# Image 1's closing stages as one program per engine

## The chip, the cores and the metric

One core of a Trainium2 chip runs the whole kernel. The metric is device microseconds of one execution, from the first instruction to the last; the number quoted for a kernel is the median of several executions. Everything is float32, or the rounded 32-bit form (`F32R`) where a value is split into a high and a low part.

## The reference

Two images of 128 channels and 64x64 pixels pass through two halves. The first is a set of deformable convolutions, the second a spectral filter over the 4096 positions taken as tokens.

```python
x1 .. x4 = branch(x, ...)            # deformable 1x1, 1x1, 3x3, 7x7: gather, blend, contract, group norm, relu
x5 = relu(group_norm(conv2d(mean(x), pool_w)))
out = relu(group_norm(conv2d(concat(x1..x5), fuse_w)))     # "fusion"
t = x + out                                                # "sum", as (2, 4096, 128) tokens
u = layernorm(t)                                           # "tokens"
ar = sum_i shift(u, i) @ Mu[i]                             # "mixtures"
U_plus, U_minus = causal FFT convolutions of u with 16 filters
spec = einsum(U_plus, s, Mpp) + einsum(U_minus, s, Mpm)    # "spectral filter"
result = t + spec + ar                                     # "output"
```

The four sets of mixture matrices are combined with weights from a softmax before use; one of them is the selected one (`hot`). The FFT is done as small discrete transforms over 128 blocks of 16 token pairs.

## The kernel before

Nearly all of the time, up to about 4943 us, is `stage_branches`: GpSimd gathers rows of the image with indirect DMAs, VectorE and ScalarE blend them, TensorE contracts them, for both images. While image 1 is in that stage, image 0's fusion, sum, tokens, mixtures and spectral filter ride along as side work, and its spectral result is in DRAM (`y2_dram`) when the stage ends. What is left then is image 1's own chain, written as six stages, each in its own `nc.Block()`: a block gives every engine a stretch of program, and no engine enters the next block before all engines, and every DMA that the block waits for, are done.

- `stage_fuse` (L1795 to L1870): SP loads eight groups of branch results (`yin`, 2 MB each, four buffers), ScalarE applies scale and relu (L1843), TensorE sums eight matmuls per group (L1822), ScalarE copies to `fu` (L1836), VectorE measures it; a group norm yields the scale `fa` and bias `fb` (last VectorE step L1707). GpSimd loads `fw`, `mus` and, when the relus are done, `mh` and `ml` (the spectral mixture matrices).
- `stage_sum` (L1887 to L1906): SP loads eight chunks of x, ScalarE makes relu(fu) in four buffers (L1894), VectorE adds (L1903) into `accum` [128, 2, 16, 128], where the second axis is the parity of the token.
- `stage_tokens` (L1958 to L2085): loads `fwd` and `fwd_edge`, then eight chunks: TensorE transposes (L2021), VectorE measures and normalises (L2058 to L2071), TensorE transposes back (L2030) and applies the discrete transform (L2035), ScalarE rounds to `hi` (L1998), VectorE makes `lo` (L2080), and SP stores six pieces a chunk to `spec_dram` (L1964). ScalarE's rounding of chunk n waits for the stores of chunk n-2. An edge term closes the stage (L2040, L2085, L1970).
- `stage_mixtures` (L2103, L2133): eight regions of 24 matmuls, added to `accum` by VectorE and stored to `t_dram`.
- `stage_spectral`: 16 passes of 8 frequencies. SP loads tiles `tt` of `kern_dram` (L2186), GpSimd loads `ut` from `spec_dram` (L2197). TensorE convolves 16 slots into four banks (L2279); ScalarE rounds each to `vh` (L2212), VectorE makes `vl` (L2263) and frees the bank; then two mixes of 48 matmuls each (L2302), interleaved with the next convolutions. Each pass is turned (L2286) and stored to `y2_dram` (L2226). A semaphore `gate` is incremented before each of ScalarE's copies and never waited for.
- `stage_output`: loads `inv`, makes `reach` on VectorE (L2378, L2382), loads four buffers of spectral results `yd` (L2356) and of `t_dram` (L2371), and for each of eight parts (four for image 0, then four for image 1) runs 32 matmuls (L2405), one VectorE add into `ob` (L2393), and at the end of each image two stores of 1 MB (L2361).

Each engine runs its instructions in written order; SP, ScalarE and GpSimd each have a queue of DMA requests.

Of the kernel before, what the change touches and what calls it, by code (L numbers as in the profile page):

```python
# [7 lines left out]
HW = H * W  # L8
# [1760 lines left out]
def stage_fuse(nc, b, y_dram, xpart, ystats, pool_w, fuse_w, gp, gf, blk16, blk8, eps5, fu, fa, fb,  # L1769
               mus_dram, m_dram, mus, mh, ml, mus_loaded, m_loaded):  # L1770

    ctx = ExitStack()
    with ctx:
        sb = lambda name, shape, dt=F32: ctx.enter_context(nc.sbuf_tensor(name, shape, dt))
        sem = lambda name: ctx.enter_context(nc.semaphore(name))
        YR = 4
        yin = [sb(f"yin{h}", [128, 2 * NBR, CH]) for h in range(YR)]
        pw = sb("pw", [C, O])
        fw = sb("fw", [128, NFC, C])
        small = sb("f_small", [128, 176])  # L1780
        ps_s = ctx.enter_context(nc.psum_tensor("ps_s", [128, 64], F32))
        ps_f = [ctx.enter_context(nc.psum_tensor(f"ps_f{h}", [C, CH], F32)) for h in range(YR)]
        f = Fusion(nc, sem, Carve(small[:, :]), ps_s[:, :], b, xpart, ystats, pw, fw, gp, gf, blk16[:, :], blk8[:, :],
                   eps5[:, 0:1], fa, fb)
        pw_loaded = sem("pw_loaded")
        fw_loaded = sem("fw_loaded")
        y_loaded = [sem(f"y_loaded{h}") for h in range(YR)]
        z_ready = sem("z_ready")
        fused = sem("fused")
        fu_ready = sem("fu_ready")  # L1790
        block = ctx.enter_context(nc.Block())

        @block.gpsimd
        def _(pool):
            pool.dma_start(fw[:], fuse_w).then_inc(fw_loaded, 16)  # L1795
            pool.dma_start(flat(mus[:]), mus_dram).then_inc(mus_loaded, 16)
            pool.wait_ge(z_ready, GI)
            for i, t in ((0, mh), (1, ml)):
                pool.dma_start(flat(t[:]).bitcast(F32), m_dram[i].rearrange("c s k e -> c (s k e)")).then_inc(m_loaded, 16)

        @block.sync
        def _(sp):
            sp.dma_start(pw[:], pool_w).then_inc(pw_loaded, 16)
# [4 lines left out]
        @block.tensor  # L1808
        def _(pe):
            pe.sem_inc(fused, YR)  # L1810
            pe.wait_ge(pw_loaded, 16)
            f.pe_pool(pe)
            f.pe_groups(pe)
            pe.wait_ge(fw_loaded, 16)
            f.pe_bias(pe)
            for g in range(GI):
                h = g % YR
                pe.wait_ge(z_ready, g + 1)
                if g >= YR:
                    pe.wait_ge(fu_ready, g - YR + 1)  # L1820
                for n in range(2 * NBR):
                    last = nc.tensor.matmul(ps_f[h][:, :], fw[:, n, :], yin[h][:, n, :],  # L1822
                                            start=(n == 0), stop=(n == 2 * NBR - 1))
                last.then_inc(fused, 1)
            f.pe_out_groups(pe)

        @block.scalar
        def _(act):
            f.act_root(act)
            act.wait_ge(f.ab_ready, 1)  # L1830

            def copy_out(g):
                act.wait_ge(fused, g + 1 + YR)
                if g == 0:
                    act.wait_ge(f.b5_ready, 1)
                nc.scalar.activation(fu[:, g * CH:g * CH + CH], ps_f[g % YR][:, :], ACT.Identity, bias=f.bias5)\  # L1836
                    .then_inc(fu_ready, 1)

            for g in range(GI):
                h = g % YR  # L1840
                act.wait_ge(y_loaded[h], 16 * (g // YR) + 16)
                for n in range(2 * NBR):
                    last = nc.scalar.activation(yin[h][:, n, :], yin[h][:, n, :], ACT.Relu, bias=f.yb[:, n:n + 1],  # L1843
                                                scale=f.ya[:, n:n + 1])
                last.then_inc(z_ready, 1)
                if g:
                    copy_out(g - 1)
            copy_out(GI - 1)
            f.act_out_root(act)

        @block.vector
        def _(dve):
            f.dve_means(dve)
            f.dve_moments(dve)
            f.dve_variance(dve)
            f.dve_affine(dve)
            f.dve_bias(dve)
            for g in range(GI):
                dve.wait_ge(fu_ready, g + 1)
                f.dve_measure(dve, g, fu)  # L1860
            f.dve_out_means(dve)
            f.dve_out_variance(dve)
            f.dve_out_affine(dve)
            dve.wait_ge(f.affine_ready, 1)


def stage_sum(nc, gate, x, b, fu, fa, fb, accum):

    ctx = ExitStack()
    with ctx:  # L1870
        sb = lambda name, shape, dt=F32: ctx.enter_context(nc.sbuf_tensor(name, shape, dt))
        sem = lambda name: ctx.enter_context(nc.semaphore(name))
        NBUF = 4
        xg = [sb(f"t_xg{h}", [C, CH]) for h in range(NBUF)]
        rb = [sb(f"t_rb{h}", [C, CH]) for h in range(NBUF)]
        x_loaded = [sem(f"tx_loaded{h}") for h in range(NBUF)]
        relu_ready = sem("relu_ready")
        t_added = sem("t_added")
        block = ctx.enter_context(nc.Block())
        NC = CH // (2 * S)  # L1880

        @block.sync
        def _(sp):
            for k in range(GI):
                if k >= NBUF:
                    sp.wait_ge(t_added, k - NBUF + 1)
                sp.dma_start(xg[k % NBUF][:, :], x[b, :, k * CH:k * CH + CH]).then_inc(x_loaded[k % NBUF], 16)  # L1887

        @block.scalar
        def _(act):  # L1890
            for k in range(GI):
                if k >= NBUF:
                    act.wait_ge(t_added, k - NBUF + 1)
                nc.scalar.activation(rb[k % NBUF][:, :], fu[:, k * CH:k * CH + CH], ACT.Relu, bias=fb, scale=fa)\  # L1894
                    .then_inc(relu_ready, 1)

        @block.vector
        def _(dve):
            by_block = lambda t: t[:, :].rearrange("c (n s p) -> c p s n", s=S, p=2)
            for k in range(GI):  # L1900
                dve.wait_ge(x_loaded[k % NBUF], 16 * (k // NBUF) + 16)
                dve.wait_ge(relu_ready, k + 1)
                nc.vector.tensor_tensor(accum[:, :, :, k * NC:k * NC + NC], by_block(rb[k % NBUF]),  # L1903
                                        by_block(xg[k % NBUF]), ALU.add).then_inc(t_added, 1)
            dve.wait_ge(t_added, GI)


def bins(spec_dram, b, half, h, s, n):
    return spec_dram[b * NF + 64 * half:b * NF + 64 * half + 64, h, :, s:s + n, :].rearrange("f r s d -> f r (s d)")


def stage_tokens(nc, b, ident, eps5, accum, uT, dft, dft_edge, spec_dram):

    ctx = ExitStack()
    with ctx:
        sb = lambda name, shape, dt=F32: ctx.enter_context(nc.sbuf_tensor(name, shape, dt))
        sem = lambda name: ctx.enter_context(nc.semaphore(name))
        un = [sb(f"un{h}", [NB, 4, C]) for h in range(2)]
        stats = [sb(f"t_stats{h}", [NB, 4, 6]) for h in range(2)]
        mv = [sb(f"t_mv{h}", [NB, 4, 2]) for h in range(2)]  # L1920
        sd = [sb(f"t_sd{h}", [NB, 4]) for h in range(2)]
        rs = [sb(f"t_rs{h}", [NB, 4]) for h in range(2)]
        fwd = sb("fwd", [NB, 2, 128])
        fwd_edge = sb("fwd_edge", [NB, 2, 128])
        hi = [sb(f"spec_hi{h}", [128, 2, CH], F32R) for h in range(2)]
        lo = [sb(f"spec_lo{h}", [128, 2, CH], F32R) for h in range(2)]
        ehi = sb("edge_hi", [128, 2, C], F32R)
        elo = sb("edge_lo", [128, 2, C], F32R)
        ps_x = [ctx.enter_context(nc.psum_tensor(f"ps_tx{h}", [NB, 4, C], F32)) for h in range(2)]
        ps_n = ctx.enter_context(nc.psum_tensor("ps_tn", [C, 4, NB], F32))  # L1930
        ps_d = [ctx.enter_context(nc.psum_tensor(f"ps_td{h}", [128, 2, CH], F32)) for h in range(2)]
        ps_e = ctx.enter_context(nc.psum_tensor("ps_te", [128, 2, C], F32))
        params = sem("t_params")
        t_turned = sem("t_turned")
        var_ready = sem("tvar_ready")
# [635 lines left out]
```

## Time and profile before

| | us |
|---|---|
| median of 3 runs | 5713.5 (5709.75 to 5720.35) |
| the profiled execution's own time | 5709.75 |
| span of its profile, first to last instruction | 5708.0 |
| TensorE busy in the span | 4676.5 (82%) |
| mean DMA rate | 260 GB/s |
| end of `stage_branches`' last copy to the end of the span | about 765 |

The span is read as one chain of stages. A share of busy time over the whole span says little, since the branch stage has another limit than the closing ones. So the tables by stretch come first: in each, who is busy, at which granted TensorE clock (1.00 is 2.4 GHz, 0.50 is 1.2 GHz) and how busy the 16 DMA engines are. In the timeline rows the bracket tells how long the engine had been idle and what released it.

### The profile page before, as it was taken

How to read it: one execution, taken by the hardware profiler on the slowest of the kernel's cores; microseconds unless marked ns; L12 is line 12 of the kernel's file. 1: busy time of each engine (PE TensorE's matmuls, PEld its weight loads, DVE VectorE, ACT ScalarE, POOL GpSimd, SP SyncE). 2: the span in 40 equal slices, each digit the busy share in tenths (PEclk: the TensorE clock that was granted, in tenths of full speed). 3: DMA queues.
4: the chain of work that ended last, by engine and by line, in shares of the span. 5: the costliest groups of instructions: out<-in, count | busy, mean ns of one | idle time of the engine just before them, and what ended most of it. 6: DMA issues, size and time to landing. Idle time of an engine off the chain costs nothing. (4 is left out here: it accounts for less than half of the span.)

```text
span 5708.0 us, 76983 instructions
## 1 busy us (share of the span) xinstructions
PE 4676.5 (82%) x19952; PEld 3090.4 (54%) x19952; DVE 3957.2 (69%) x13968; ACT 2667.3 (47%) x6459; POOL 3819.4 (67%) x4127
## 2 busy tenths in 40 slices
PE   6888888888888887666766678888888888569998
PEld 6666666566656665222333345555555555246776
DVE  4777777777887777666667766666666666436664
ACT  2444444444444444334544445555555555335663
POOL 4777777777777777777777777777777777302221
PEclk9999999999999999779998899999999999789999
DMA  6888888889888878788988999999999998655555
GB/s 207 256 270 250 261 259 262 259 256 310 292 301 251 262 239 266 236 259 268 306 270 286 297 304 297 294 298 285 305 287 305 287 301 263 228 185 159 151 144 187
DMA packets 663166, 1484.39 MB, mean 260 GB/s; under 512 B 104695, under 2 KB 285178, under 8 KB 661242
## 3 DMA queue, kind: packets, MB, share of 16 engines
q0 software_dynamic: 318816, 1031.83, 58.4%
q1 hardware_dynamic: 263946, 307.29, 17.5%
q10 hardware_dynamic: 80016, 140.86, 7.5%
q8 instruction: 151, 2.47, 0.2%
q14 instruction: 237, 1.94, 0.1%
HBM read 1366.36 MB, written 113.21 MB: 259 GB/s over the span
## 5 line engine op out<-in xcount | busy, mean ns | idle before, releaser
L842 POOL DMA_INDIRECT G<-table,om x3840 | 3665.0, 954 | 1200.3 <-issue 1141.4
L1140 DVE SCALAR_TENSOR_TENSOR ps_a<-G,omw,ps_a 128x128 f32<-128x128 f32 x7680 | 2077.3, 350 | 1258.9 <-ACT ps_a L874 1240.3
L1436 PE MATMUL ps_y<-sT,RR 128*128 128x512 f32 x3840 | 2005.0, 649 | 20.0 <-issue 10.5
L874 ACT ACTIVATE ps_a<-G,om 128x128 f32<-128x128 f32 x3840 | 1192.3, 356 | 1316.6 <-DVE acc L1140 941.9
L1420 PE MATMUL ps_t<-ident,acc 128*128 128x128 f32 x3840 | 654.2, 295 | 869.7 <-DVE acc L1140 840.0
L1420 PEld LDWEIGHTS ps_t<-ident,acc 128*128 128x128 f32 x3840 | 428.9, 145 | 1294.9 <-DVE acc L1140 1272.0
L882 ACT ACTIVATE sT<-ps_t 128x512 f32<-128x512 f32 x960 | 572.2, 596 | 1183.9 <-PE ps_y L1436 1183.2
L1140 DVE SCALAR_TENSOR_TENSOR acc<-G,omw,ps_a 128x128 f32<-128x128 f32 x3840 | 1071.6, 341 | 0.0
L1436 PEld LDWEIGHTS ps_y<-sT,RR 128*128 128x128 f32 x3840 | 716.0, 207 | 555.7 <-issue 554.6
L1408 PEld LDWEIGHTS ps_shared<-wom,arena 128*128 128x128 f32 x2940 | 418.1, 192 | 99.4 <-issue 99.4
L1408 PEld LDWEIGHTS ps_c<-wom,arena 128*128 128x128 f32 x2940 | 415.4, 191 | 102.0 <-issue 102.0
L2263 DVE TENSOR_TENSOR vl<-ps_v,vh 128x512 fp32r<-128x512 f32 x512 | 329.1, 685 | 172.5 <-ACT vh L2212 172.4
L1408 PE MATMUL ps_shared<-wom,arena 128*128 128x147 f32 (+1 forms) x2940 | 424.8, 296 | 0.0
L1408 PE MATMUL ps_c<-wom,arena 128*128 128x147 f32 (+1 forms) x2940 | 421.6, 294 | 0.0
L2197 POOL DMA_DIRECT2D ut<-spec_dram x256 | 131.3, 513 | 427.2 <-PE ps_v L2279 308.1
L2212 ACT ACTIVATE vh<-ps_v 128x512 fp32r<-128x512 f32 x512 | 289.9, 596 | 192.6 <-PE ps_v L2279 180.4
L1541 PE MATMUL ps_shared<-arena 128*128 128x256 f32 x1024 | 264.3, 380 | 0.0
L1541 PE MATMUL ps_turn<-arena 128*128 128x256 f32 x1024 | 263.4, 380 | 0.0
L1541 PEld LDWEIGHTS ps_shared<-arena 128*128 128x128 f32 x1024 | 196.0, 191 | 62.1 <-issue 33.7
L1541 PEld LDWEIGHTS ps_turn<-arena 128*128 128x128 f32 x1024 | 195.6, 191 | 62.1 <-issue 34.2
L2302 PE MATMUL ps_yf<-vh,mh 128*128 128x512 f32 x512 | 207.2, 405 | 0.0
L2302 PE MATMUL ps_yf<-vh,ml 128*128 128x512 f32 x512 | 206.1, 403 | 0.0
(283 smaller groups left out, 3224.9 us busy)
## 6 DMA issues: line engine op xcount, KB each, us to landing
RR<-in_regw ACTq DMA_DIRECT2D x480, 256.0 KB, 4.6
G<-table,om POOLq DMA_INDIRECT x3840
tt_first<-kern_dram SPq DMA_DIRECT2D x256, 192.0 KB, 6.7
tt<-kern_dram SPq DMA_DIRECT2D x256, 192.0 KB, 3.3
y_dram<-yb SPq DMA_DIRECT2D x64, 512.0 KB, 7.3
arena<-y_dram SPq DMA_DIRECT2D x64, 256.0 KB, 4.8
yin<-y_dram SPq DMA_DIRECT2D x8, 2048.0 KB, 14.1
spec_dram<-arena SPq DMA_DIRECT2D x48, 256.0 KB, 4.7
```

Of the source, the lines that this page charges most:

```text
L842: pool.indirect_dma_start(G[k % RING][:, j, :], None, tables[g // GI], bass.IndirectOffsetOnAxis(ap=om[g % 2][:, j, 0, k:k + 1].bitcast(I3 ...
L874: last = nc.scalar.activation(ps_a[:, j, :], G[k % RING][:, j, 0:C], ACT.Copy, scale=om[g % 2][:, j, 1, k:k + 1])
L882: nc.scalar.activation(sT[n % 2][:, :], ps_t[:, :], ACT.Copy).then_inc(copied, 1)
L1140: ins = nc.vector.scalar_tensor_tensor(out, G[k % RING][:, j, c * C:(c + 1) * C], omw[g % 2][:, 3 * j + c - 1, k:k + 1], ps_a[:, j, :], AL ...
L1408: last = nc.tensor.matmul(out[:, :, 0:columns(tap)], win[:, kx, row:row + 2, :].rearrange("c y x -> c (y x)"), wom[:, tap, :, 0:columns(ta ...
L1420: last = nc.tensor.transpose(ps_t[:, 128 * j:128 * j + 128], acc[n % 3][:, j, :], ident[:, :])
L1436: last = nc.tensor.matmul(ps_y[:, half, :], taps[:, 128 * half:128 * half + 128], sT[n % 2][:, :], start=(k == t0), stop=(k == ends[br] - 1))
L1541: last = nc.tensor.matmul(y_ps[h % 2][:, 0:2 * C], m_first[:, c, k, :], V[u % 2][:, :, k, :], start=(c == 0 and k == 0), stop=(c == 1 and ...
L2197: pool.dma_start(ut[j][:, lo:lo + n, :].rearrange("p a d -> p (a d)").bitcast(F32), src[bass.ds(i * FG + j, 1), :, :, :] .rearrange("f s h ...
L2212: nc.scalar.activation(vh[c][:, n, :, :], spread(ps_v[n % BANKS]), ACT.Copy).then_inc(v_high, 1)
L2263: nc.vector.tensor_tensor(vl[c][:, n, :, :], spread(ps_v[n % BANKS]), vh[c][:, n, :, :].bitcast(F32), ALU.subtract).then_inc(v_low, 1)
L2302: last = nc.tensor.matmul(ps_y[q][:, :], m[:, c, k, :], v[c][:, :, k, :], start=(c == 0 and k == 0 and n == 0), stop=(c == 1 and k == KF - ...
```

## The change

The six stages become one function, `stage_close`, with one block. All semaphores and most buffers are allocated once; buffers that are used at different times share memory (`early`, `final`). Each engine's work follows in the old order, with waits on the semaphores of the data in place of the ends of blocks. In detail:

- sum: the relu is done in place in `fu`; x is loaded into a free `yin` buffer as soon as group 4 has been fused; the eight adds become sixteen of half the size, all of parity 0 first, so that the transposes of parity 0 wait for eight of them only.
- tokens: `fwd` and `fwd_edge` are requested on GpSimd's queue at the start; of the six stores of a chunk SP issues three and GpSimd three.
- mixtures: TensorE goes on to them after the last transform, without waiting for the stores.
- spectral: the tiles of the first half pass are requested right after fusion; `ut` when the spectrum is stored. The first pass is taken out of the loops of SP and VectorE. `gate` is gone.
- output: `inv` and `reach` are made during fusion. `yd` and the `t_dram` pieces of image 0 are requested once the next to last mix is done, into memory that it has freed. Image 1's `yd` are requested part by part, three DMAs instead of two. The add of a part is two of half the size.

```diff
+        with ExitStack() as first:
+            yin = [early(f"yin{h}", [128, 2 * NBR, CH]) for h in range(3)]
...
+        with ExitStack() as final:
+            yd = [end(f"yd{c}", [128, 2, PS, C]) for c in range(PARTS)]
+            oacc = [end(f"o_acc{c}", [C, PS, NB]) for c in range(PARTS)]
+            ob = {outs[-1]: end("ob_last", [C, HW])}
+            end("under_second_half", [C, 2 * SLOTS * KF * 2 * S])
+            ob[outs[0]] = end("ob_first", [C, HW]) if len(outs) > 1 else ob[outs[-1]]
...
+        def store_spectrum(q, half):
+            for n in range(NCH):
+                p, s = chunks[n]
+                q.wait_ge(lo_ready, n + 1)
+                for h, t, _ in SPECTRA:
+                    q.dma_start(bins(spec_dram, b, half, h, (S + 1) * p + 4 * s, 4),
+                                t[n % 2][:, half, :].bitcast(F32)).then_inc(spec_stored[n % 2][half], 16)
+            q.wait_ge(elo_ready, 1)
...
         @block.sync
         def _(sp):
...
+            sp.wait_ge(fused, YR + 5)
+            for k in range(GI):
+                sp.dma_start(yin[0][:, k, :], x[b, :, k * CH:k * CH + CH]).then_inc(x_loaded[k], 16)
+            sp.wait_ge(fused, YR + GI)
+            sp.wait_ge(f.b5_ready, 1)
+            for j in range(FG):
+                load_tile(0, 0, j)
+            store_spectrum(sp, 0)
+            for p in range(2):
+                sp.wait_ge(m_added, QS * (p + 1))
+                sp.dma_start(t_dram[:, 2 * b + p, :], accum[:, p, :, :].rearrange("c s n -> c (s n)")).then_inc(t_stored, 16)
+            with sp.Fori(0, NI - 1) as i:
+                for j in range(FG):
+                    load_tile(i, 1, j)
+                for j in range(FG):
+                    load_tile(i + 1, 0, j)
...
+            sp.wait_ge(mixed, SECOND_LAST_MIXED)
+            sp.wait_ge(t_stored, 32)
...
+            for n, (o, c) in enumerate(parts[:PARTS]):
...
+                load_part(n, 0, 128)
+                load_part(n, 128, 256 - 2 * FG)
+                if o != b:
+                    load_part(n, 256 - 2 * FG, 256)
+            sp.wait_ge(y_stored, ALL_STORED)
+            for n, (o, c) in enumerate(parts):
...
+                if n >= PARTS:
+                    sp.wait_ge(inverted, 2 * (n - PARTS + 1))
...
         @block.gpsimd
...
+            pool.dma_start(fw[:], fuse_w).then_inc(fw_loaded, 16)
+            pool.dma_start(flat(mus[:]), mus_dram).then_inc(mus_loaded, 16)
+            pool.dma_start(fwd[:], dft.rearrange("n (h m) -> n h m", h=2)).then_inc(dft_loaded, 16)
+            pool.dma_start(fwd_edge[:], dft_edge.rearrange("n (h m) -> n h m", h=2)).then_inc(dft_loaded, 16)
+            pool.dma_start(inv[:], idft).then_inc(inv_loaded, 16)
...
+            store_spectrum(pool, 1)
+            wait_spectrum(pool)
...
         @block.scalar
...
+            for k in range(GI):
+                v = fu[:, k * CH:k * CH + CH]
+                nc.scalar.activation(v, v, ACT.Relu, bias=fb1, scale=fa1).then_inc(relu_ready, 1)
...
-                act.sem_inc(gate, 1)
...
         @block.vector
...
+            for p in range(2):
+                for k in range(GI):
+                    if p == 0:
+                        dve.wait_ge(x_loaded[k], 16)
+                        dve.wait_ge(relu_ready, k + 1)
+                    nc.vector.tensor_tensor(accum[:, p, :, k * NC:k * NC + NC], ...).then_inc(t_added, 1)
...
         @block.tensor
...
+            transform(NCH - 1)
+            pe.wait_ge(mus_loaded, 16)
+            pe.wait_ge(edge_zeroed, 1)
+            pe.wait_ge(uT_ready, NCH)
+            for n, (p, q) in enumerate(chunks):
+                if n == 3:
+                    pe.wait_ge(elo_ready, 1)
...
             pe.wait_ge(m_loaded, 32)
+            pe.wait_ge(lo_ready, NCH)
+            pe.wait_ge(m_added, NCH)
...
```

## Rows read from the trace of the kernel before

**Rows 1.** Busy time by stretch, after the branch stage; columns in the first line.

```profile
core 0: us, PE busy (x) PEld busy (x) DVE busy (x) ACT busy (x) POOL busy (x), PEclk, DMA share, GB/s
4955.80:4968.80 13.00, 2.64 (x10) 2.35 (x10) 5.07 (x28) 0.30 (x2) 1.17 (x2) 0.50 0.90 323
5038.20:5052.70 14.50, 0.00 (x0) 0.00 (x0) 8.46 (x8) 6.18 (x8) 0.10 (x1) 0.50 0.52 163
5052.70:5093.10 40.40, 28.68 (x100) 15.89 (x100) 30.69 (x118) 13.95 (x32) 0.00 (x0) 0.81 0.63 238
5093.10:5105.74 12.64, 0.00 (x0) 0.03 (x1) 1.62 (x3) 1.36 (x3) 0.00 (x0) 0.58 0.73 270
5105.74:5112.44 6.70, 6.70 (x27) 6.20 (x27) 0.00 (x1) 0.00 (x0) 0.00 (x0) 0.52 0.00 0
5112.44:5136.26 23.82, 23.10 (x168) 21.66 (x166) 5.49 (x8) 0.00 (x0) 0.00 (x0) 1.00 0.11 45
5145.53:5161.15 15.62, 10.18 (x17) 4.49 (x18) 10.21 (x16) 8.67 (x16) 5.13 (x10) 0.50 0.97 233
5161.15:5166.70 5.55, 5.55 (x15) 4.29 (x13) 2.67 (x4) 2.28 (x4) 1.71 (x4) 0.50 0.27 78
5166.70:5639.79 473.09, 473.09 (x2031) 378.00 (x2030) 316.18 (x492) 294.01 (x522) 121.35 (x237) 1.00 0.53 145
5639.79:5651.31 11.52, 11.52 (x49) 8.84 (x47) 0.00 (x0) 0.00 (x0) 0.00 (x0) 1.00 0.00 0
5651.31:5668.27 16.96, 0.66 (x6) 0.45 (x5) 1.65 (x5) 1.19 (x2) 0.00 (x0) 0.61 0.69 248
5668.27:5673.88 5.61, 5.61 (x34) 5.61 (x35) 0.00 (x0) 0.00 (x0) 0.00 (x0) 0.67 1.01 409
5673.88:5699.38 25.50, 25.24 (x224) 24.86 (x222) 13.72 (x8) 0.00 (x0) 0.00 (x0) 1.00 0.90 338
```

**Rows 2.** The chain that ended last: start us, us, what.

```profile
5657.33 10.80 DMA yd<-y_dram
...
5685.17 10.29 DMA yd<-y_dram
...
5699.38 1.88 DVE ob L2393
```

**Rows 3.** Timeline around the sum, VectorE and ScalarE: start us, us, instruction, idle before.

```profile
5036.47 0.16 DVE L1707 TENSOR_TENSOR fb<-gf,fb 128x1 f32<-128x1 f32 x1
5041.10 8.60 DVE L1903 TENSOR_TENSOR accum<-t_rb,t_xg 128x512 f32<-128x512 f32 x8 [4.47 <-DMA t_xg<-in_x]
5053.86 0.89 DVE L2058 BATCH_NORM_STATS2 t_stats<-ps_tx 128x6 f32<-128x128 f32 x4 [4.17 <-PE ps_tx L2021]
...
5038.19 2.93 ACT L1894 ACTIVATE t_rb<-fu,fb,fa 128x512 f32<-128x512 f32 x4 [2.34 <-PEq L1773]
```

**Rows 4.** Timeline, the end of the tokens and the mixtures, TensorE and VectorE.

```profile
5092.48 0.61 PE L2040 MATMUL ps_te<-un,fwd_edge 128*128 128x128 f32 x4
...
5096.09 0.41 DVE L2085 TENSOR_TENSOR edge_lo<-ps_te,edge_hi 128x256 fp32r<-128x256 f32 x1
...
5115.74 0.69 DVE L2133 TENSOR_TENSOR accum<-accum,ps_m 128x512 f32<-128x512 f32 x1 [2.62 <-PE ps_m L2103]
```

**Rows 5.** Waits, 5052 to 5162: us in total, times, longest.

```profile
PE ps_v L2279 <- DMA ut<-spec_dram: 13.5, 6, 10.0
...
ACT spec_hi L1998 <- DMA spec_dram<-spec_lo: 3.0, 2, 2.0
```

**Rows 6.** DMA issues, 5060 to 5162: KB each, median us to landing.

```profile
spec_dram<-spec_lo SPq DMA_DIRECT2D x16, 256.0 KB, 2.8
...
ut<-spec_dram POOLq DMA_DIRECT2D x8, 96.0 KB, 5.3
```

**Rows 7.** Timeline of the first convolutions, VectorE.

```profile
5153.23 2.48 DVE L2263 TENSOR_TENSOR vl<-ps_v,vh 128x512 fp32r<-128x512 f32 x4 [0.65 <-ACT vh L2212]
```

**Rows 8.** The page's costliest groups: GpSimd's requests for `ut`.

```profile
L2197 POOL DMA_DIRECT2D ut<-spec_dram x256 | 131.3, 513 | 427.2 <-PE ps_v L2279 308.1
```

More of the change, by code:

```diff
@@ L1790, in stage_fuse @@
         fu_ready = sem("fu_ready")
[L1791 to L1799, printed above, removed]
+        x_loaded = [sem(f"tx_loaded{k}") for k in range(GI)]
@@ new lines, in stage_close @@
+        inverted = sem("inverted")
+        out_added = sem("out_added")
+        o_stored = sem("o_stored")
+        work = ExitStack()
+        block = work.enter_context(nc.Block())
+        SPECTRA = ((0, hi, ehi), (1, hi, ehi), (2, lo, elo))
+        SRC = ((0, 2), (1, 0))
+        QROW = 2 * 2 * S * KF
+        y2_tiles = y2_dram[b * NF:(b + 1) * NF].rearrange("(i t f) p r s e -> i t (f p r s) e", t=4, f=2)
+        parts = [(o, c) for o in outs for c in range(PARTS)]
+        PC = PARTS // 2
@@ L2095 @@
-SEGMENTS = ((0, 16, 0), (16, 32, 1), (32, 64, 2), (64, 128, 3))
-def mix_tokens(nc, out, mus, uT, p, q, segments):
-    for lo, hi, seg in segments:
-        for lag in range(3):
-            src, shift = (p - lag) % 2, (p - lag) // 2
-            s0 = 1 + 4 * q + shift
-            last = nc.tensor.matmul(out[:, :, lo:hi], mus[:, lag, seg, :], uT[:, src, s0:s0 + 4, lo:hi],
-                                    start=(lo == 0 and lag == 0), stop=(lag == 2), skip_group_check=True)
-    return last
@@ L2258, in _ @@
             dve.sem_inc(v_low, BANKS)
-            with dve.Fori(0, NI) as i:
+            f.dve_means(dve)
+            f.dve_moments(dve)
+            f.dve_variance(dve)
+            f.dve_affine(dve)
+            f.dve_bias(dve)
+            so = Steps(dve, out_step)
+            dve.wait_ge(inv_loaded, 16)
+            so.then(nc.vector.memset(reach[:], 0.0))
+            for i in range(SEG):
+                n = NB >> i
+                ins = nc.vector.scalar_tensor_tensor(reach[:, :, 0:n], inv[:, :, 0:n], hot[:, i:i + 1],
+                                                     reach[:, :, 0:n], ALU.mult, ALU.add)
+                if i < SEG - 1:
+                    so.then(ins)
+                else:
+                    ins.then_inc(inv_ready, 1)
@@ new lines, in split @@
+            def split(n):
+                p, q = chunks[n]
+                h = n % 2
+                dve.wait_ge(hi_ready, n + 1)
+                for half in range(2):
+                    last = nc.vector.tensor_tensor(lo[h][:, half, :], ps_d[h][half][:, :],
+                                                   hi[h][:, half, :].bitcast(F32), ALU.subtract)
+                last.then_inc(lo_ready, 1)
+                if p == 1 and q == QS - 1:
+                    dve.wait_ge(ehi_ready, 1)
+                    nc.vector.tensor_tensor(elo[:, :, :], ps_e[:, :, :], ehi[:, :, :].bitcast(F32),
+                                            ALU.subtract).then_inc(elo_ready, 1)
```

747 lines of the change are left out of this document (327 added, 420 removed).

## The prediction

> **What bounds the kernel now.** I read the busy time by stretch first, over the last 765 us only, since the change touches nothing before it. The longest stretch is the spectral loop: TensorE is busy in all 473.09 us of it at granted clock 1.00, that is 2.4 GHz, and the DMA engines are half idle [rows 1]. The change leaves the loop's matmuls and their order as they are, so no time can come out of it. What can go is what lies around it. Four stretches show TensorE with little or nothing to do: 14.50 us at the sum, 12.64 us between the last transform and the mixtures, 15.62 us of first convolutions with TensorE at 1.2 GHz and the DMA engines 97% busy, and 16.96 us between the last mix and the output [rows 1]. The chain that ended last confirms the final one: TensorE there waits 10.80 us for a load of `yd` that was requested only when the spectral block had ended [rows 2]. The timelines then give the limits of each gap by engine, and the waits name who ended it.
>
> **The change, part by part.** I follow one chain, from fusion to the last store, and ask at each stage how much earlier its end comes. All durations are those of the profiled execution.
>
> *Fusion, +0.5 us.* ScalarE's relus set this stage before and after. What is new at its start is 0.38 MB on GpSimd's queue (`fwd`, `fwd_edge`, `inv`) while `fw`, `mus` and the first `yin` are coming in at 323 GB/s [rows 1]. If all of it went ahead of the first `yin`, it would cost 0.38 / 0.323 = 1.2 us, and if all went behind, nothing; I take 0.5. `reach` on VectorE hides while VectorE waits for the first fused group (it is busy 5.07 of the 13 us before [rows 1], with the small steps of the norm); it costs nothing there, and its own 1.65 us (VectorE between mix and output [rows 1]) if `inv` came so late that this cover was gone.
>
> *Sum, -5.5 us.* Before, the last step of the group norm ends at 5036.47 + 0.16 = 5036.63, and the first measurement of tokens starts at 5053.86: 17.2 us [rows 3]. In it lie two ends of blocks, the load of x (VectorE idle until it lands, 4.47 us), eight adds of 8.60 us together, and the load of `fwd`. Afterwards x and `fwd` lie ready. Four relus take 2.93 us [rows 3], so one follows another after some 0.71 us and lasts 0.81: the eighth ends after 7 x 0.71 + 0.81 = 5.8 us. The half adds of parity 0 keep up with them. A half add isn't in the trace. Its cost lies between half of 1.075 us and the whole; the nearest rows are two VectorE adds with one PSUM source, 0.41 us at 256 elements and 0.69 at 512 [rows 4], a ratio of 0.6, so I take 0.65. Then 0.65 for the last half add of parity 0 and 8 x 0.65 = 5.2 for parity 1, which VectorE does before it can measure: 5.8 + 0.65 + 5.2 + 0.1 = 11.7, against 17.2. With half adds of 1.075 us the stage would be 0.9 us longer than before, with 0.54 6.5 us shorter. The transposes of parity 0 hide beside the parity 1 adds.
>
> *Tokens, 0 us.* The stage is paced by VectorE, busy 30.69 of 40.40 us [rows 1], and its instructions stay. Two waits of ScalarE for stores add up to 3.0 us [rows 5]; the longer of them falls on the last chunk, where it no longer matters, since TensorE goes on without it. The stores are now half on SP's queue and half on GpSimd's. This adds a thing that the trace of before doesn't show: 256 KB stores on GpSimd's queue. On SP such a store lands in 2.8 us, and GpSimd's 96 KB loads landed in 5.3 us, next to full DMA engines [rows 6]. Behind GpSimd's wait for `lo_ready` nothing else is queued until the `ut` loads; whoever waits for its stores is ScalarE, two chunks later. Two chunk periods of 40.40 / 8 = 5.05 us, less some 3.5 for the chunk's own transform, rounding and splitting, leave about 6.5 us for three issues (3 x 0.51 [rows 8]) and a landing, so 5 us of landing are free. At 5.3 every second chunk is 0.3 us late, three times: +1. At SP's 2.8 a little of the 3.0 comes back: -1. I take 0.
>
> *Mixtures, -12.65 and -3.4 us.* TensorE's last transform ends at 5092.48 + 0.61 = 5093.09 [rows 4]; the first mixture matmul came at 5105.74, after the remaining stores had been issued and had landed. Now it follows at once. `uT` is complete by then. The third region's wait for `elo_ready` is met by VectorE's step at 5096.09 [rows 4], before TensorE gets there. Moreover, the first region took 6.70 us at 1.2 GHz, while VectorE's adds show 0.69 + 2.62 = 3.3 us for each later one at 2.4 GHz [rows 1, 4]. The gap of 12.64 us is where the clock fell to 0.58. Without it, TensorE comes out of a stretch at 0.81 that ended at full clock, so I take 3.3 for the first region too, a gain of 3.4; 0 if the clock falls all the same.
>
> *First convolutions, -13.3 us.* Before, the last mixture add ended at 5136.26 and the first mix began at 5161.15: 24.9 us, of which TensorE waited 13.5 for `ut` [rows 5]. The two are now apart: even if the last stores land no earlier than before, at 5105.7, GpSimd needs 16 x 0.513 = 8.2 us to request `ut` [rows 8] and 5.3 to land the last [rows 6], so all of it is there at 5119.2, counted from the old transforms. The mixtures end at 5093.1 + 8 x 3.3 = 5119.5 on that count, and the tiles `tt` were requested long before. So the ring of four banks sets the pace: 10.18 / 17 = 0.60 for the first convolution, 8.67 / 16 = 0.54 for its rounding, 10.21 / 16 = 0.64 for its split [rows 1] and 0.5 of handovers, 2.3 us, and fifteen more behind VectorE, which does four in 2.48 us [rows 7]: 15 x 0.62 = 9.3. Sum 11.6 instead of 24.9. The bound above is the old ramp, 15.62 us [rows 1], which would leave -9.3. The clock at the start of the loop I leave as before, 5.55 us at 1.2 GHz [rows 1], since the ramp has TensorE waiting between slots as it had; if it stays at 2.4 GHz, another 2.8 us go.
>
> *Loop, 0 us.* TensorE is never idle in it, so neither `gate` nor the changed loops of SP and VectorE are seen.
>
> *Output, -15.5, -2.0, +0.7 and -0.9 us.* Image 0's `yd` is requested when the next to last mix ends, 11.52 us before the last one does [rows 1]. With copies and transposes after it (0.66 on TensorE, 1.19 for two copies on ScalarE [rows 1]), TensorE is ready 11.5 + 1.5 = 13.0 us after the request. Before, the first part landed 10.80 us after its last request [rows 2], with the same loads behind it. Three requests are put at 0.51 each, GpSimd's row [rows 8] for want of one of SP; that makes 12.3, just hidden. So TensorE starts 1.5 us after the last mix and not 16.96 after it: -15.5, with at worst +3 if the loads of ScalarE's queue hold them up more than before. As TensorE has hardly stopped, the first part runs at 2.4 GHz: 25.50 / 7 = 3.6 us, not 5.61 [rows 1]: -2.0. Image 1's parts are requested when the buffer four parts before is free, 4 x 3.6 - 3 x 0.51 = 12.9 us before they are needed, and the last landing was 10.29 us [rows 2]; but the first of them also waits for the last pass's store, and DMA engines were 90% busy in this stretch [rows 1]. I put +0.7 for that, between 0 and 3. The last add is half as large, 1.0 us for 1.88 [rows 2]: -0.9. The last 2 MB of stores stay.
>
> **The sum**: 0.5 - 5.5 + 0 - 12.65 - 3.4 - 13.3 - 15.5 - 2.0 + 0.7 - 0.9 = -52.0 us. On the profiled execution's 5709.75 us this is 5657.7; that execution is the lowest of the three, and 3.75 below their median. On the median of 5713.5 it is 5661.5, which is my forecast.
>
> **The rivals.** *GpSimd's stores are starved.* In the tokens stage VectorE is busy 76% of the time [rows 1]. If GpSimd could set up transfers only while VectorE is idle, three issues of 0.51 us would take 1.54 / 0.24 = 6.4 us, and with a landing of 5.3 against the 6.5 us of room the stores would be 5.2 us late for every second chunk, three times: +16, giving 5677. Against it: in the loop GpSimd issued 256 such DMAs at 0.513 us each beside a VectorE that was busy for 316 of 473 us [rows 1, 8]. By the Trainium skill, page "SBUF — State Buffer", section "SBUF: two separate sides", a DMA from GpSimd's queue has its descriptors written by GpSimd, which a VectorE operation in a two-port mode locks out. The rows agree with no lock for adds that read PSUM. Chance 0.06.
>
> *The ramp isn't shortened.* If the 15.6 us are the ring's and not the loads', and the output loads land late as well, the bounds give +4 and +3 and the time is 5668.5. For it: VectorE and ScalarE were both busy in more than half of the ramp [rows 1]. Chance 0.12.
>
> *Slower: the loop runs at the lower clock.* TensorE came to 2.4 GHz after 5.55 us of unbroken mixes [rows 1]. If the loop had gaps, from tiles that land too late or copies that lag, and stayed at 1.2 GHz, a pass of 128 matmuls of 11.52 / 48 = 0.24 us would take up to twice as long, as the first region of the mixtures did (6.70 for 3.3), 30.7 us more. From 1.7 of the 16 passes on, the gain is gone; with four of them the time is 5784. Against it: the DMA engines are 53% busy there [rows 1], and nothing in the loop waits for a load. Chance 0.03, of which 0.01 with so few passes that it ends within 0.2%.
>
> *The change doesn't do what it says.* If a shared buffer kept `yd` and `ut` waiting as long as before, the 13.3, 15.5 and 2.0 us would stay, and the time would be 5692; if the other waits came back as well, 5713. Against it: the waits of the new code name events that come early on the chain above, such as the next to last mix. Chance 0.04, of which 0.02 within 0.2%.
>
> **How the numbers follow.** My forecast, with a range of its own of 5652 to 5672, has 0.75. The lower end of the whole range takes off the clock's 2.8, 1 each of half adds and tokens, 1.2 of fusion and the output, and the 3.75 by which the profiled execution lies below the median: 5651.8; for the 10.6 that three executions of one kernel spread over I go to 5648. The upper end takes in the starved stores and most of the ramp's bound: 5680. A measurement of this kernel can tell 0.2%, 11.4 us, from no change. Faster by more than that 0.95, within it 0.03, slower 0.02.
>
> **What would show it.** In the profile after: x landed and VectorE's first token measurement about 11.7 us after the group norm; half adds of 0.65; the mixtures' first matmul within 1 us of the edge transform at clock 1.00; no wait for `ut` in the first convolutions and a ramp of 11 to 12 us; a loop of 473 us plus its start as before; output matmuls 1.5 us after the last mix, and no wait for `yd` above 1 us. ScalarE waiting for the stores of GpSimd's half, or clocks of 0.5 at the mixtures or the output, would make it wrong.

## The result, and the profile after

The median fell from 5714.3 us (5709.75 to 5720.35, four runs) to 5678.5 us (5675.2 to 5681.2, four runs): a ratio of 0.9934, 95% interval 0.9922 to 0.9947, or 35.8 us. The forecast was 5661.5 us, a gain of 52.0. The time is 17 us above the forecast. It lies outside the forecast's own range of 5652 to 5672 and inside the whole range up to 5680, and the missing part has one place, the output. The profiled execution took 5679.5 us, its span 5677.3.

The two profiles can't be laid over each other as they stand. The part ahead of the change, which is the same code in both, ended at 4955.8 us before and at 4961.7 after (in the runs below between 4952.8 and 4962.0). So everything below goes by the lengths of stages, and the span's fall of 30.7 us stands for 36.6 from that point on.

The profile after, busy time by stretch, with the columns of [rows 1]: start of fusion, sum, tokens, regions, first convolutions, first mixes, the rest of the loop, output, and the last stores.

```profile
core 0: us, PE busy (x) PEld busy (x) DVE busy (x) ACT busy (x) POOL busy (x), PEclk, DMA share, GB/s
4961.70:4974.71 13.01, 2.65 (x10) 2.36 (x10) 5.17 (x28) 0.30 (x1) 2.88 (x6) 0.50 0.87 316
5043.27:5053.91 10.64, 1.97 (x8) 1.57 (x8) 9.34 (x17) 5.75 (x8) 0.00 (x0) 0.50 0.64 151
5053.91:5093.76 39.85, 24.83 (x94) 14.18 (x95) 30.56 (x119) 13.85 (x32) 11.64 (x19) 0.88 0.66 238
5093.59:5120.92 27.33, 26.61 (x194) 25.02 (x192) 7.11 (x11) 1.36 (x3) 13.45 (x25) 1.00 0.62 212
5121.13:5132.83 11.70, 8.80 (x17) 4.29 (x18) 9.66 (x16) 8.92 (x16) 0.00 (x0) 0.66 0.84 214
5132.83:5138.38 5.55, 5.55 (x15) 4.34 (x13) 2.67 (x4) 2.28 (x4) 1.71 (x4) 0.50 0.34 86
5138.38:5623.01 484.63, 484.62 (x2079) 386.86 (x2077) 315.69 (x492) 295.02 (x522) 121.66 (x237) 1.00 0.53 148
5623.01:5669.49 46.48, 35.54 (x260) 34.34 (x260) 15.63 (x15) 1.20 (x2) 0.00 (x0) 0.89 0.92 256
5669.49:5677.30 7.81, 0.00 (x0) 0.00 (x0) 1.02 (x1) 0.00 (x0) 0.00 (x0) 0.81 0.65 269
```

The stretch of 12.64 us without TensorE ahead of the regions is gone, and so is most of the one ahead of the loop [rows 1]. The regions run at 2.4 GHz from their first matmul. The loop is as long as it was. The line to stop at is the last but one: the stretch of the output's matmuls lasts 46.5 us, and in all of it the DMA engines are 0.92 busy while they move only 256 GB/s. Before, 338 GB/s came at a share of 0.90, and 409 at 1.01 [rows 1].

The chain that ended last, after (start us, us, what; short pieces left out), from the last mix on, where [rows 2] had two waits for `yd`:

```profile
5608.07 14.95 PE bank L2364 x63
...
5625.01 14.93 DMA y_dram<-yt
...
5645.87 14.54 DMA yd<-y_dram
5660.44 9.05 PE bank L2391 x64
5669.52 1.02 DVE ob_last L2259
```

A store of 256 KB that landed 2.3 us after its request before the change (requested at 5653.5, landed at 5655.8) now takes 14.9. Image 1's loads wait for it, and the last load on the chain takes another 14.5. Image 0's loads are late as well: TensorE waits for `yd` five times, three of them within image 0's four parts (of 32 matmuls each), which end at 5645.2.

```profile
5624.20 3.81 PE L2391 MATMUL bank<-reach,yd 128*128 128x128 f32 x32
5629.27 3.84 PE L2391 MATMUL bank<-reach,yd 128*128 128x128 f32 x32 [1.26 <-DMA yd<-y_dram]
5633.86 3.84 PE L2391 MATMUL bank<-reach,yd 128*128 128x128 f32 x32 [0.75 <-DMA yd<-y_dram]
5639.77 5.47 PE L2391 MATMUL bank<-reach,yd 128*128 128x128 f32 x32 [2.07 <-DMA yd<-y_dram]
5649.04 9.04 PE L2391 MATMUL bank<-reach,yd 128*128 128x128 f32 x64 [3.81 <-DMA yd<-y_dram]
5660.44 9.04 PE L2391 MATMUL bank<-reach,yd 128*128 128x128 f32 x64 [2.36 <-DMA yd<-y_dram]
```

The DMA view of the changed kernel from image 0's first request on (queues: packets, MB, share; requests: KB each, median us to landing):

```profile
q1 hardware_dynamic: 2928, 12.58, 64.5%
...
yd<-y_dram SPq DMA_DIRECT2D x8, 512.0 KB
...
yd<-y_dram SPq DMA_DIRECT2D x8, 448.0 KB
...
yd<-y_dram SPq DMA_DIRECT2D x8, 64.0 KB
y_dram<-yt ACTq DMA_DIRECT2D x1, 256.0 KB, 14.9
```

The second half of each part, 128 rows of 4 KB, is now loaded as 112 rows (448 KB) and 16 rows (64 KB). So that the pieces fit the rows that the last pass stores, the change cuts across partitions.

### The profile page after: what moved, and what is told of

Its sections match the earlier page's. It is cut to its first block and busy times, and to the rows that moved or that the text cites. A ratio compares the mean times of both kernels' runs of the same rounds, so it can differ in the third digit from the quotient of the medians.

```text
span 5677.3 us, 76341 instructions
## 1 busy us (share of the span) xinstructions
PE 4652.8 (82%) x19952; PEld 3079.1 (54%) x19952; DVE 3958.8 (70%) x13984; ACT 2668.5 (47%) x6459; POOL 3849.7 (68%) x4157
## 5 line engine op out<-in xcount | busy, mean ns | idle before, releaser
L1436 PE MATMUL ps_y<-sT,RR 128*128 128x512 f32 x3840 | 1987.5, 644 | 22.2 <-ACT yb L890 12.3
L2237 DVE TENSOR_TENSOR vl<-bank,vh 128x512 fp32r<-128x512 f32 x512 | 328.0, 685 | 160.5 <-ACT vh L2097 160.4
L2097 ACT ACTIVATE vh<-bank 128x512 fp32r<-128x512 f32 x512 | 291.1, 597 | 162.5 <-PE bank L2341 149.0
L2364 PE MATMUL bank<-vh,mh 128*128 128x512 f32 x512 | 207.3, 405 | 0.0
L2364 PE MATMUL bank<-vh,ml 128*128 128x512 f32 x512 | 206.2, 403 | 0.0
```

The costliest lines, as they stand in the source:

```text
L1436: last = nc.tensor.matmul(ps_y[:, half, :], taps[:, 128 * half:128 * half + 128], sT[n % 2][:, :], start=(k == t0), stop=(k == ends[br] - 1))
L2097: nc.scalar.activation(vh[c][:, n, :, :], spread(ps_v[n % BANKS]), ACT.Copy).then_inc(v_high, 1)
L2237: nc.vector.tensor_tensor(vl[c][:, n, :, :], spread(ps_v[n % BANKS]), vh[c][:, n, :, :].bitcast(F32), ALU.subtract).then_inc(v_low, 1)
L2364: last = nc.tensor.matmul(ps_y[q][:, :], m[:, c, k, :], v[c][:, :, k, :], start=(c == 0 and k == 0 and n == 0), stop=(c == 1 and k == KF - ...
```

## The experiments

Two lengths tell the theories apart: the ramp, from the last add of the regions to the first matmul of the mix (24.9 us before, 11.9 after), and the output stage, from the end of the last mix to the end of the span (56.7 us before, 54.3 after). The times of the runs:

| kernel | median us | ratio, 95% interval | ramp | output stage | last store to landing |
|---|---|---|---|---|---|
| the change | 5678.5 | 0.9934 (0.9922 to 0.9947) | 11.9 | 54.3 | 14.9 |
| whole rows | 5664.2 | 0.9907 (0.9890 to 0.9923) | 12.1 | 40.9 | 7.4 |
| store first | 5680.8 | 0.9936 (0.9919 to 0.9953) | 11.9 | 52.9 | 9.2 |
| cut by columns | 5667.6 | 0.9914 (0.9897 to 0.9930) | 11.9 | 41.7 | 6.8 |
| halves of 64 rows | 5674.3, one run | | 11.9 | 47.0 | 12.3 |
| late `ut` | 5670.9 | 0.9924 (0.9907 to 0.9940) | 18.5 | 41.0 | 7.4 |
| late output loads | 5677.1 | 0.9937 (0.9920 to 0.9953) | 11.9 | 52.7 | 2.3 |
| stores on one queue | 5659.6, one run | | 11.9 | 41.1 | 7.3 |
| filled ramp | 5663.7 | 0.9911 (0.9894 to 0.9927) | 11.7 | 40.3 | 7.5 |
| combined | 5657.5 | 0.9909 (0.9896 to 0.9923) | 11.7 | 40.2 | 7.5 |
| combined, loads split | 5661.0 | 0.9919 (0.9906 to 0.9933) | 11.7 | 39.2 | 4.4 |

**Whole rows.** The edit, for both images:

```diff
-                load_part(n, 128, 256 - 2 * FG)
-                if o != b:
-                    load_part(n, 256 - 2 * FG, 256)
+                load_part(n, 128, 256)
...
-                pe.wait_ge(yd_loaded[c], 48 * (n // PARTS + 1))
+                pe.wait_ge(yd_loaded[c], 32 * (n // PARTS + 1))
```

> Every half of a part of the output's spectrum is loaded in one transfer of 128 partitions, as the kernel before did it, in place of 112 and 16 partitions; the order and the time of the requests stay. Measured by the output stage, from the end of the last mix to the end of the span: 56.7 us in the kernel before, 54.3 us in the changed one. Theory R (the pieces of 112 and 16 partitions slow the transfers: packets of 4 KB took 195 to 317 ns after the change and 159 to 184 ns before): packets fall to about 165 ns, the last pass's store lands about 6 us after its request instead of 14.9, TensorE runs its 256 matmuls nearly without a break (about 36 us at 0.141 us each), and the stage takes 45 to 48 us; about 8 us faster than the changed kernel. Theory Q (the store is late because it is queued on ScalarE's queue behind four loads of 512 KB): packets may be shorter, but the store still takes 12 us or more, and the stage 52 to 55 us. Theory E (transfers beside the mix are slow whatever their shape): packets stay above 220 ns until the mix ends, and the stage 52 to 55 us.

The stage fell to 40.9 us, below even the 45 to 48 that theory R gave it. Its chain, and its busy time (the first stretch is the end of the mix, beside image 0's loads; the second the output's matmuls):

```profile
5616.81 7.36 DMA y_dram<-yt
...
5626.06 10.74 DMA yd<-y_dram
5636.80 0.04 issue
5636.85 11.00 PE bank L2386 x96
```

```profile
5603.47:5614.80 11.33, 11.33 (x48) 8.65 (x46) 0.00 (x0) 0.00 (x0) 0.00 (x0) 1.00 0.89 311
5614.80:5647.83 33.03, 29.77 (x260) 29.20 (x260) 15.75 (x15) 1.19 (x2) 0.00 (x0) 1.00 0.91 347
```

At the same share of 0.91 the engines now move 347 GB/s instead of 256. TensorE stands still for 3.3 of 33.0 us and keeps 2.4 GHz. Theory E falls: beside the mix the loads run at 311 / 0.89 = 349 GB/s of full share (the rate divided by the busy share), against 271 / 0.93 = 291 in the changed kernel:

```profile
5611.68:5623.01 11.33, 11.32 (x48) 8.65 (x46) 0.00 (x0) 0.00 (x0) 0.00 (x0) 1.00 0.93 271
```

Theory Q falls as the main cause, since the store still stands behind the same four loads on its queue and lands in 7.4 us.

**Store first.** ScalarE's order at the end of the loop:

```diff
-            for n in range(PARTS):
-                load_acc(n)
             copy_y(i, 1)
             copy_yt(i)
+            for n in range(PARTS):
+                load_acc(n)
```

> The changed kernel with one edit: ScalarE copies and stores the last pass first and asks for image 0's four accumulator loads after it; the pieces of 112 and 16 partitions stay. Theory Q (the store's place in the queue): the store lands within 6 us of its request, image 1's loads start 8 to 10 us sooner, and the output stage falls from 54.3 to 45 to 48 us. Theory R (slow transfers): the store lands sooner, but the same 12 MB still move at 230 to 295 GB/s with the transfer engines already busy, so the last load lands at most 3 us sooner, and the stage takes 51 to 56 us. Theory E: as R, with slow packets while the mix runs and short ones after it.

The store takes 9.15 us with nothing ahead of it on its queue, more than the 7.36 that it takes behind four loads where the loads are whole. The stage is 1.4 us shorter, within what theory R gave it, and the kernel is not faster than the change. Its chain:

```profile
5618.97 9.15 DMA y_dram<-yt
...
5631.83 16.19 DMA yd<-y_dram
5648.06 13.86 PE bank L2391 x96
```

What the store saves is lost elsewhere. The accumulator loads now come after it: VectorE gets the first of them at 5629.45, and its late adds hold TensorE up for 5.15 us. The load that is waited for last takes 16.19 us instead of 14.54. So this run alone doesn't clear the store's place in the queue; whole rows and the next run do.

**Cut by columns.** As many pieces of the same sizes, each over all 128 partitions:

```diff
-                load_part(n, 0, 128)
-                load_part(n, 128, 256 - 2 * FG)
-                load_part(n, 256 - 2 * FG, 256)
+                load_part(n, 0)
+                load_part(n, 1, 0, PS - 1)
+                load_part(n, 1, PS - 1, PS)
```

> The changed kernel with the second half's two pieces cut along the row instead of along the partitions: 448 KB and 64 KB as before, the same number of requests, but each over all 128 partitions (3,584 and 512 bytes of each row). Theory R (it is the partitions that a piece covers): 3,584-byte packets take about 150 ns and 4 KB ones about 165, the store lands within 8 us, the stage takes 45 to 49 us, as in the run with whole loads. Theory N (it is the number of pieces, twelve more small requests): nothing changes, 53 to 56 us.

41.7 us, within 0.8 of whole rows. So neither the number of requests nor small pieces cost the 13 us, but the cut across partitions. The output's matmuls in this run:

```profile
5622.51:5656.33 33.82, 29.77 (x260) 29.20 (x260) 15.75 (x15) 1.20 (x2) 0.00 (x0) 1.00 0.91 339
```

**Halves of 64 rows.** Across partitions again, at another row:

```diff
-                load_part(n, 128, 256 - 2 * FG)
+                load_part(n, 128, 192)
...
-                    load_part(n, 256 - 2 * FG, 256)
+                    load_part(n, 192, 256)
```

> The changed kernel with the second half cut into two pieces of 64 partitions in place of 112 and 16; pieces and requests as many as in the changed kernel. Theory R in the form that the partitions a piece covers are what counts (fewer than 128 at a time): packets above 220 ns, store later than 10 us, stage 52 to 58 us. Theory R in the form that 112 and 16 rows use fewer of the 16 transfer engines (the short completion packets on SyncE's queue are 368 between 5605 us and the end, 80 fewer than 16 for each of its 28 requests): 64 rows divide by 16, all engines take part, packets about 165 ns, stage 45 to 49 us.

```profile
5625.47:5664.66 39.19, 32.50 (x260) 31.65 (x260) 15.69 (x15) 1.20 (x2) 0.00 (x0) 0.91 1.01 302
```

```profile
q1 hardware_dynamic: 3008, 12.58, 69.1%
```

Neither form fits alone. The rate, 302 / 1.01 = 299 GB/s of full share, is far nearer to the changed kernel's 256 / 0.92 = 278 than to whole rows' 381, so pieces of fewer than 128 partitions do move slowly, though all 16 engines take part: of 3008 packets 2048 are loads of 4 KB and 512 stores of 8 KB, which leaves 448 short ones, 16 for each of 28 requests. But the stage is 7.3 us shorter than with 112 and 16. In the changed kernel 368 are left, 80 too few, which points to requests in which some engines had no share. The Trainium skill, page "DMA: Bandwidth & Descriptors", section "Why a DMA increments its semaphore by 16 and not by 1", lets a transfer run on the largest number of engines up to 16 that divides the first dimension on both sides. That would be 14 for 56 frequencies in 112 rows and 8 for 8 in 16, and the trace agrees: 8 x (16 + 14 + 8) + 4 x 16 = 368. The Trainium skill, page "SBUF — State Buffer", section "Door 1: The DMA port swizzle", says that 64 partitions reach half of the ports that 128 reach. The slow pieces of 64 agree in kind, but no run here shows a port. How much of the 7.3 us the missing engines cost, no run took apart either.

**Late `ut`.** From here on with whole rows. GpSimd asks for the first spectrum tiles only after the regions:

```diff
+            pool.wait_ge(regions_mixed, NCH)
             with pool.Fori(0, NI) as i:
                 load_spectrum(i)
```

> The kernel with whole loads (first experiment), and GpSimd asks for the first spectrum tiles (16 requests, 8.2 us of issue) only when all regions are mixed. It undoes one of the parts on which the forecast's third term rests (first convolutions, minus 13.3 us, bound minus 9.3). The ramp, from the last add of the regions to the first matmul of the mix, was 24.9 us in the kernel before and 11.9 to 12.1 us in the runs after. If the request's place alone makes the short ramp: 21 to 25 us, and the time 9 to 13 us longer than the kernel with whole loads. If only the first tile's landing comes ahead of the ramp, and the later ones stay ahead of VectorE's pace (two requests of 0.51 us for each two convolutions, against 1.38 us of VectorE): 16 to 19 us, the time 5 to 7 us longer, and the rest of the 13 us belongs to the block that is no longer begun there. If the tiles were hidden anyway: 12 us and no change.

```profile
5119.03:5137.57 18.54, 9.93 (x17) 4.97 (x18) 9.75 (x16) 8.76 (x16) 8.28 (x16) 0.60 0.68 200
```

The ramp takes 18.5 us, 6.5 more than with whole rows, and from the last add of the regions to the end this kernel takes 549.6 us against 543.1: the second of the three cases. (The medians differ by 6.7 us, but they come from two series whose kernels before differ by 3.0 the other way.) TensorE waits 6.3 us for the first tile and for later ones hardly at all. So about half of the 13 us in the term "first convolutions" is the request's place, and 24.9 - 18.5 = 6.4 us went with something else in the change. The way from block to block is the likely place, but no run took that apart.

**Late output loads.** Whole rows, but all requests behind the last store:

```diff
+            sp.wait_ge(y_stored, ALL_STORED)
             for n, (o, c) in enumerate(parts[:PARTS]):
...
-            for n in range(PARTS):
-                load_acc(n)
             copy_y(i, 1)
             copy_yt(i)
+            act.wait_ge(y_stored, ALL_STORED)
+            for n in range(PARTS):
+                load_acc(n)
```

> The kernel with whole loads, but all loads of the output, the accumulators' too, wait for the last pass's store, as in the kernel before. It prices the early requests by themselves: the output stage (end of the last mix to the end of the span) was 40.9 us with early whole loads and 56.7 us in the kernel before. Theory A (early requests carry the gain, as the forecast's last term has it): the store lands in about 2.4 us, the first matmul of the output starts 11 to 14 us later than with early loads, and the stage takes 51 to 55 us. Theory B (the split adds and the joined program carry it): the stage takes 42 to 46 us.

```profile
5617.89 2.31 DMA y_dram<-yt
...
5620.93 8.16 DMA yd<-y_dram
5629.22 12.71 PE bank L2388 x96
...
5642.53 10.65 DMA yd<-y_dram
5653.22 7.43 PE bank L2388 x64
```

Theory A: 52.7 us, 11.8 more than with early whole loads, and the matmuls start 13.4 us after the last mix instead of 1.2. The early requests are thus worth 12.2 us of the 15.8 by which TensorE starts earlier; the other 3.6 come with late requests too. In the change the cut loads gave nearly all of it back, and its stage of 54.3 us is even longer than this one. On idle engines the store lands in 2.3 us.

**Stores on one queue.** SyncE issues GpSimd's half of the spectrum's stores as well:

```diff
-            store_spectrum(pool, 1)
```

> The kernel with whole loads, and SyncE issues all stores of the spectra, GpSimd none of them. The stretch from the first measurement of tokens to the end of the edge transform took 39.2 us in the kernel before, 39.7 to 41.9 in the runs after. If GpSimd's half of the stores holds the hand-over (the rival that was given a chance of 0.06): the stretch takes 37 to 39 us and the regions start earlier by as much. If two queues help: 41 to 46 us, since SyncE then issues 54 requests of about 0.6 us alone (32 us). If neither queue decides: 39 to 42 us.

```profile
5047.06:5087.93 40.87, 28.19 (x94) 15.22 (x95) 30.73 (x119) 14.55 (x34) 0.00 (x0) 0.80 0.67 248
```

40.9 us, like the other runs (39.7 to 41.9). Neither queue decides. The rival in which GpSimd's stores are starved is out, since the stretch is no shorter without GpSimd's stores than with them (39.85 us in the changed kernel). The Trainium skill, page "SBUF — State Buffer", section "SBUF: two separate sides", has GpSimd locked out of writing descriptors by some VectorE operations. No effect of that shows in this pair of stretches.

**Filled ramp.** Two matmuls whose product nobody reads, behind each of the first 16 convolutions:

```diff
             for n in range(SLOTS):
                 convolve(0, 0, n)
+                for k in range(2):
+                    nc.tensor.matmul(bank[4][:, 0:384], mh[:, 0, 0, :], flat(ml[:, 0, 0:3, :]), start=True, stop=True)
```

> The kernel with whole loads, and TensorE fills its waits in the ramp with two further matmuls of 384 columns after each of the 16 first convolutions, into a bank that nobody reads. In all runs the granted clock fell to 0.50 in the ramp and the mix's first 5.6 us ran at 1.2 GHz. If the idle of the ramp is what lowers the clock: the clock stays at 1.00, the mix's first 48 matmuls with their convolutions end 2.5 to 3.5 us sooner (17.2 to 17.6 us in the runs so far), and the ramp stays at 11.5 to 12.5 us. If the clock falls all the same: the filling matmuls run at 1.2 GHz, the ramp grows to 14 us or more and the time by 2 us or more.

The ramp and the first 5.55 us of mixes, to be held against the fifth and sixth stretch of the changed kernel:

```profile
5122.41:5134.07 11.66, 9.97 (x49) 8.75 (x50) 9.66 (x16) 9.23 (x16) 0.00 (x0) 1.00 0.81 217
5134.07:5139.62 5.55, 5.55 (x25) 4.45 (x24) 3.96 (x7) 4.12 (x8) 2.59 (x6) 1.00 0.48 127
```

The clock holds at 2.4 GHz, 25 matmuls go through in the time of 15, and the stretch from first to last mix falls from 490.1 us (whole rows) to 487.6. The medians, 5663.7 and 5664.2, don't resolve this: they carry the varying part ahead of the change.

**Combined**, and **combined with the loads split.** Whole rows, filled ramp, and image 1's first halves ahead of the wait for the store; then also two of ScalarE's loads behind it:

```diff
+            for n in (PARTS, PARTS + 1):
+                sp.wait_ge(inverted, 2 * (n - PARTS + 1))
+                load_part(n, 0, 128)
             sp.wait_ge(y_stored, ALL_STORED)
...
-            for n in range(PARTS):
+            for n in range(2):
                 load_acc(n)
             copy_y(i, 1)
             copy_yt(i)
+            for n in range(2, PARTS):
+                load_acc(n)
```

> Whole loads, the filled ramp, and the first halves of image 1's first two parts asked for as soon as their buffers are free, ahead of the wait for the last store (these rows are stored in earlier passes). The output stage was 40.9 us with whole loads and 40.3 us with whole loads and filled ramp; in it the transfer engines were busy for 0.73 of the six microseconds in which SyncE waited for the store. If the loads still limit the stage: 38 to 39.5 us, and the kernel 3 to 5 us below the one with whole loads alone. If TensorE limits it (256 matmuls at 0.114 us each are 29.3 us of it, between 1.2 us ahead and 7.9 us behind): 39.5 to 40.5 us, and about 2.7 us below, from the ramp alone.

> As the run before it, and ScalarE asks for two of image 0's four accumulator parts ahead of the last pass's copies and store and for two behind them, so that the store has half as much queued ahead of it. If the store's landing (7.4 us after its request with whole loads) still holds image 1's second halves: the store lands in 4 to 6 us, and the stage takes 37.5 to 39 us. If it does not: the stage is within 0.5 us of the run before it.

The first gives 40.2 us, no more gain than the filled ramp alone. That is the time forecast for the case in which TensorE limits the stage, but its chain still runs through the store (7.52 us) and a load behind it (8.18 us): the wait only moved from first halves to second halves. The second gives 39.2, with the store landing in 4.4 us. That fits neither of its cases, which were up to 39 us and within 0.5 us of the run before it. From the last add of the regions to the end the kernels take 556.4 us (the change), 543.1 (whole rows), 539.6 (filled ramp), 539.5 and 538.5. Against the kernel before, the last four are 0.8 to 0.9% faster. By these stages they are 13 to 18 us shorter than the change; by the ratios (0.9907 to 0.9919 against 0.9934) they stand below it too, with intervals that overlap at the ends.

## Why the prediction was right in part, and where it was wrong

Stage by stage, in us. Measured is the difference of the two profiles' stages:

| step | predicted | measured |
|---|---|---|
| fusion | +0.5 | +0.70 |
| sum, group norm to first measurement | -5.5 | -6.56 |
| tokens | 0 | +0.61 |
| start and clock of the mixtures | -16.05 | -16.00 |
| first convolutions | -13.3 | -12.98 |
| loop | 0 | +0.01 |
| output: TensorE's start | -15.5 | -15.77 |
| output: matmuls from first to last | -1.3 (-2.0 and +0.7) | +14.21 |
| output: last half add and stores | -0.9 | -0.84 |
| sum | -52.0 | -36.62 |

**The failed step** is in the output: the loads of `yd` were taken to be as fast as before. The matmuls take 45.3 us from first to last (31.1 before) where 29.8 were forecast, 15.5 us that no other term makes up for. Two terms share them. One is "I put +0.7 for that, between 0 and 3", for image 1's loads: its four parts take 24.3 us, where 14.8 before and +0.7 give 15.5, so 8.8 too many. The other is the -2.0, a first part at 2.4 GHz, with no further wait for image 0. The first part does take 3.8 us, but the next three wait: the four take 21.0 us, where 16.3 before and -2.0 give 14.3, so 6.7 too many. The sentence on image 1 named the right wait, that the first of these loads "also waits for the last pass's store", and the right resource. But both terms took the speed of the loads from the kernel before: a last landing of 10.29 us for image 1, and for image 0 "the same loads behind it". They were not the same loads. The diff cuts the second half of each part at partition 112, for both images, and the prediction counted the third request as time of issue and nothing else. Its own sign, "no wait for `yd` above 1 us", failed with waits of up to 3.81 us.

With whole rows image 0's parts run without a wait in 14.5 us, all the matmuls take 31.9 us, and the stage takes 15.9 us less than before, against 17.7 forecast; the whole kernel then stands 53.3 us under the kernel before by the medians, and 50.1 by the two profiles from the start of fusion on. What was missed is thus the cut. The early start by itself holds its price, 15.77 us for 15.5.

That the time lies inside the whole range is luck: the upper end of 5680 was put there for starved stores and a long ramp, and neither came.

**The half adds** were put at 0.65 us; sixteen took 9.87, or 0.617 each:

```profile
5044.19 9.87 DVE L2189 TENSOR_TENSOR accum<-fu,yin 128x256 f32<-128x256 f32 x16 [0.96 <-ACT fu L2062]
5053.91 0.95 DVE L2198 BATCH_NORM_STATS2 t_stats<-bank 128x6 f32<-128x128 f32 x4
```

The stage took 10.7 us, not 11.7. **The mixtures** start on the end of the edge transform and stay at 2.4 GHz, as forecast. **The first convolutions** took 11.9 us for a forecast of 11.6, with no wait for `ut`. **The tokens** stage was put at 0 and took 0.61 us more here, and 0.5 to 2.7 more in the runs after (39.7 to 41.9 us against 39.2); what lengthens it stays open. **The clock at the loop's start** fell as before; the 2.8 us that were named for the other case are there to be had, 2.5 with a filled ramp.

Of the rivals, the lower clock in the loop and a shared buffer that holds loads back did not come. Of "the ramp isn't shortened", the clause that "the output loads land late as well" came true, through a mechanism that was not in it.

## What to carry to other kernels

When a load is cut to make part of it independent, cut it along the row and keep all 128 partitions; the cut across partitions here slowed the transfers that ran beside it, the small store included. A busy share near 1 with a falling GB/s meant slower packets here, not more bytes, so read the two columns together. Cost each load of a diff anew, by its shape, before taking its duration from the kernel before.

## What was not expected of the hardware

- Loads of 112 and 16 partitions for half of the bytes of `yd` took the rate from 376 (338 / 0.90) to 278 GB/s of full share; pieces of 64 gave 299, and the same bytes cut by columns 339 / 0.91 = 373. Why a piece of fewer partitions is slower while all engines take part stays open here.
- A 256 KB store landed in 2.3 us on idle engines, in 7.4 beside whole loads, and in 14.9 beside cut ones.
- Matmuls that nobody reads, put into TensorE's waits, kept its clock at 2.4 GHz through the ramp and cost the ramp nothing (11.7 against 12.1 us).
